# Extra bf16 matmuls into an unread PSUM bank where TensorE waits, in a four-layer gated attention and mixture kernel

### What is the reference?

```python
x = x + tanh(g_xattn[0]) * L0_xattn(layernorm(x), ctx)      # one head
x = x + tanh(g_ffn[0])   * L0_ffn(layernorm(x))             # quantised weights: qw in the kernel
x = x + tanh(g_xattn[1]) * L1_xattn(layernorm(x), ctx)      # one head
x = x + tanh(g_ffn[1])   * L1_ffn(layernorm(x))             # 16 experts, top 4, all computed
x = x + tanh(g_xattn[2]) * L2_xattn(layernorm(x), ctx)      # 16 heads of 8
x = x + tanh(g_ffn[2])   * L2_ffn(layernorm(x))             # 8 experts, top 2, rows sent to them
x = x + tanh(g_xattn[3]) * L3_xattn(layernorm(x), ctx)      # 16 heads of 8
x = x + tanh(g_ffn[3])   * L3_ffn(layernorm(x))             # 8 experts, top 2, rows sent to them
```

### Which lines change?

A helper issues n matmuls of the bf16 identity (weights) with 512 columns of the int8 weights of layer 0, `qw`, which stay in SBUF. They go to a PSUM bank that holds nothing that is still read. The helper is called before and after the bias row, at the end of steps 2 and 3 and after the last turned probabilities of the 16-head loops, after the wait at the start of `blocks_tensor`, around the second half's ranks, and ahead of the turn of block 9 in layer 2. `A.multi` is true in layers 2 and 3.

```diff
@@ heads_tensor, body
                     turn_probs(i, 1)
+                if (i := at(0)) is not None and i.t in (2, 3):
+                    keep_busy(pe, 5, 4)
+                if (i := at(5)) is not None and i.t == TILES - 1:
+                    keep_busy(pe, 22 if A.L == 2 else 10, 4)
                 step = route_step(at)
@@
+        def keep_busy(pe, n, bank):
+
+            for _ in range(n):
+                pe.matmul(ps[:, bank, :], ident16[:, :], qw[:, 0, :], start=True, stop=True)
+
         def att_row_tensor(pe, A, wo):
+            if A.L == 2:
+                keep_busy(pe, 11, 0)
             x_ready(pe, A.sub)
@@
                 pe.matmul(ps[:, 7, 0:P], ones[0:1, :], att_row[0:1, A.L, 1, :], start=A.L == 2, stop=True).then_inc(row_done, 1)
+                if A.multi:
+                    keep_busy(pe, 22 if A.L == 2 else 12, 6)
             pe.wait_ge(row_copied, A.L + 1)
@@
         def blocks_tensor(pe, B):
             L, W, nc_ = B.layer, B.wide, len(B.pieces)
             x_ready(pe, 2 * L + 1)
+            keep_busy(pe, 18, 5)
@@
             route_logits(pe, B, 1)
             if L == 3:
                 turn_expert(pe, 4)
+            else:
+                keep_busy(pe, 10, 5)
             rank_rows(pe, B, 1)
+            if L == 2:
+                keep_busy(pe, 10, 5)
             if L == 3:
@@
             for s in range(BLOCKS + 2):
+                if L == 2 and s + 1 == WHOLE:
+                    keep_busy(pe, 36, 5)
                 if s + 1 < BLOCKS:
                     turn_rows(s + 1)
```

### What does the profiler show before the change?

How to read it: one execution, slowest core, us unless ns; L and a number is a source line. 1 busy time by engine, 2 the same in 40 slices (tenths; PEclk the granted TensorE clock), 3 DMA queues, 4 the chain that set the end, 5 groups by cost and what they waited for, 6 DMA issues and landing times.

```text
span 741.2 us, 18707 instructions
## 1 busy us (share of the span) xinstructions
PE 584.1 (79%) x5772; PEld 486.9 (66%) x5775; DVE 527.9 (71%) x2055; ACT 389.5 (53%) x996; POOL 306.9 (41%) x367
## 2 busy tenths in 40 slices
PE   0885755967999999599985476996999858899980
PEld 0763434856799999467664376994666646899980
DVE  4797986879877777658888563785698875456671
ACT  0566865954344444266662164773666523767650
POOL 4857350000000000245651667666766436754442
PEclk9996576986999999769998577997899975999995
DMA  6116006000000000000000133543200022222423
GB/s 178 24 43 273 40 6 183 2 9 7 8 22 21 21 14 7 1 2 3 3 3 10 53 80 94 144 137 126 69 3 3 2 82 64 69 85 65 123 63 99
DMA packets 48112, 41.52 MB, mean 56 GB/s; under 512 B 12414, under 2 KB 42652, under 8 KB 47772
## 3 DMA queue, kind: packets, MB, share of 16 engines
q1 hardware_dynamic: 43420, 30.79, 14.5%
q0 software_dynamic: 4608, 9.68, 3.7%
HBM read 24.19 MB, written 16.24 MB: 55 GB/s over the span
## 4 chain that ended last, share of the span: by engine, by line
PE 60%; DVE 18%; issue 7%; POOL 6%; ACT 4%; DMA 3%; SPq 2%; POOLq 0%; DVEq 0%; ACTq 0%
PE ps L1842 11%; PE ps L1250 8%; PE ps L1852 5%; PE ps L777 4%; POOL expert_rows L1922 3%; PE ps L787 2%; PE ps L800 2%; PE ps L1269 2%; PE ps L1267 2%; PE ps L1268 2%; PE ps L825 2%; PE ps L793 2%; PE ps L830 1%; PE ps L1823 1%; PE ps L764 1%
## 5 line engine op out<-in xcount | busy, mean ns | idle before, releaser
L637 POOL TENSOR_SCALAR xn<-x,moments,rstd 128x128 f32<-128x128 f32 x32 | 25.4, 794 | 202.3 <-DVE rstd L628 200.7
L1842 PE MATMUL ps<-space,xT 128*128 128x128 f32 (+1 forms) x800 | 106.8, 283 | 0.0
L1842 PEld LDWEIGHTS ps<-space,xT 128*128 128x128 f32 (+1 forms) x800 | 99.2, 195 | 0.0
L1407 DVE SCALAR_TENSOR_TENSOR x<-ps,ew,x 128x128 f32<-128x128 f32 x272 | 76.4, 343 | 28.2 <-PE ps L1250 25.1
L1922 POOL DMA_INDIRECT expert_rows<-sent,slot x64 | 62.1, 970 | 63.3 <-DVE slot L1643 45.0
L1689 DVE TENSOR_TENSOR space<-sg,ps 128x256 f32<-128x256 f32 x120 | 41.3, 372 | 53.4 <-PE ps L1852 46.3
L1935 POOL DMA_INDIRECT expert_results<-space,b_to x62 | 59.4, 957 | 42.7 <-DVE b_to L1684 28.6
L1250 PE MATMUL ps<-w_dn,space 128*128 128x128 f32 x544 | 73.0, 282 | 4.4 <-DVE space L1423 4.4
L1250 PEld LDWEIGHTS ps<-w_dn,space 128*128 128x128 f32 x544 | 69.0, 193 | 10.1 <-DVE space L1423 5.3
L1302 ACT ACTIVATE space<-ps 128x512 f32<-128x512 f32 x64 | 38.2, 597 | 58.2 <-PE ps L1269 57.8
L1772 ACT COPY xT<-w_block 128x512 f32 (+1 forms) x80 | 55.9, 698 | 15.7 <-issue 11.6
(11 more groups left out here) (319 smaller groups left out, 1497.5 us busy)
## 6 DMA issues: line engine op xcount, KB each, us to landing
expert_rows<-w_block SPq DMA_DIRECT2D x2, 2700.0 KB, 11.3
space<-expert_rows SPq DMA_DIRECT2D x80, 67.5 KB
x_split<-expert_results SPq DMA_DIRECT2D x16, 256.0 KB, 3.6
w_block<-in_L_ffn_w_dram SPq DMA_DIRECT2D x2, 1024.0 KB, 7.2
space<-in_L_ffn_w_dram SPq DMA_DIRECT2D x32, 64.0 KB, 1.8
space<-in_L_ffn_W_dram SPq DMA_DIRECT2D x32, 64.0 KB, 2.2
space<-in_L_ffn_W_dram SPq DMA_DIRECT2D x8, 176.0 KB, 2.4
w_block<-in_L_ffn_w_dram SPq DMA_DIRECT2D x2, 512.0 KB, 9.8
```

The costliest lines, as they stand in the source:

```text
L1407: last = dve.scalar_tensor_tensor(x[:, t, :], ps[:, BANK_Y[g % 2], P * j:P * j + P], ew[:, t, bass.ds(n.n, 1)], x[:, t, :], ALU.mult, ALU.add)
L1842: last = pe.matmul(ps[0:size, bank[s % 2], P * c:P * c + P], b_w[:, s % 2, W * k + off:W * k + off + size], b_xT[:, s % 2, :], start=True, ...
```

### How fast was the old version?

| | |
|---|---|
| median of 3 runs | 743.96 us (742.63 to 745.58) |
| the profiled execution | 743.05 us, span 741.2 us |
| TensorE matmul busy | 584.1 us (79% of the span) |
| VectorE, ScalarE, GpSimd busy | 527.9, 389.5, 306.9 us |
| TensorE on the chain that ended last | 60% of the span |
| mean granted TensorE clock | 0.869 |

### What was predicted before the run?

TensorE at half clock was taken as the bound; 8 us from two loop heads, 4 and 1 from the third layer's routing and restart, 3 to 4 from the last routing made 16 to 17, taken as 15: 729 us, range 722 to 739.

### Faster or slower?

The edit saved 1.5% of the run time.

The changed kernel takes 732.53 us (median of 4 runs, 730.77 to 733.66), against 743.3 us for the kernel before on the same chip: 10.8 us less; the ratio is 0.9847, 95% interval 0.9824 to 0.987. The profiled executions have spans of 730.6 us and 741.2 us, and the mean granted TensorE clock rises from 0.869 to 0.914.

What follows compares the result with a forecast made beforehand.

Steps and rivals of the forecast that it cites:

- The cost of a dummy: Waits of TensorE: one 512-column matmul takes about 0.23 us at full clock; 22 are 5 us, about the wait they fill.
- The heads of the 16-head loops: Loop heads: TensorE's 13 of 17 us halve, giving 6.5, less 2 to 2.5 for dummies and waits: 4 us, twice.
- a single fall of the clock: Anywhere in the kernel: a gap may still let the clock fall once, so 15 us is taken instead of 16 to 17.
- The routing of layer 2: Third layer's routing: about 8 us of TensorE at low clock halve, 4 us less, within the 5 that GpSimd is free.
- The warm start of block 9: Ninth block, after the third layer's routing: its own restart at full clock gives 1 us more.
- The routing of the last layer: Last layer's routing: has the same form as the third layer's and gives 3 to 4 us.
- The sum: Whole kernel: the terms together give 16 to 17 us, taken as 15 in case the clock falls once.

### Why was the prediction right, and which of its terms were off?

- **What was at stake.** The forecast was 729 us with 722 to 739; measured were 732.53 us against 743.3 us on the same chip, 10.8 us less. The direction and the mechanism held: added 512-column matmuls whose result nobody reads (dummies) in the waits keep the granted clock up, and the real work behind the waits runs in about half the time. The main cause of the gain is that clock: with the same number of added matmuls, in the same places, but 16 columns wide instead of 512, the kernel took 741.47 us against 742.77 us for the kernel before, and the granted clock was 0.50 in the head of the first 16-head loop again. The Trainium skill, "TensorE: Matmul & The Clock Gate", Part 1, says that the throttled state is the default and that activity releases it; the traces agree, 0.50 from 308 us on with TensorE idle, 1.00 with it filled.
- **The cost of a dummy.** 0.23 us was taken from a real matmul of 512 columns; 22 of them took 4.85 us, 0.22 each. In a wait longer than they are, they don't delay the work behind it (the first turned tile starts at 311.16 us with the wide ones and at 311.26 with the 16-column ones); in a shorter one, as ahead of block 9 of layer 2, they stand in the way. The Trainium skill, "TensorE: Matmul & The Clock Gate", section "Wait — 56ns, not 53.3ns?", has 215.7 ns for 512 columns at full clock; the trace agrees, 7.77 us for 36 being 216 ns each.
- **The heads of the 16-head loops.** The forecast had 4 us for each. Measured from the traces: 4.4 us in layer 2, and 5.2 us between block 10 of layer 2 and the first sums of layer 3, of which 0.5 lie in the blocks. The term held for layer 2, where the head takes 18.53 us before, 18.49 with the 16-column dummies and 13.95 with the wide ones. In layer 3 it came out at 4.7 us for the head by itself, 18.56 to 13.90, but part of that is luck of the trace of before: with the 16-column dummies, which hold no clock, that head took 15.30 us, as the clock came back from 516 us instead of after 524. Against that execution the dummies gave 1.4 us.
- **Given back in the same loops.** The forecast set aside 1 to 2 us for a single fall of the clock. The step that was mis-sized is this allowance: the clock fell in both loops, from 389 to 393 us and from 580 to 591 us, and until the last sums or the first scatter the lead shrank by 1.4 and 1.6 us, 3 in all. In layer 2 this came again, 71.22 and 71.16 us from the first to the last tile's sums against 71.26, in two kernels that differ from the change only in the dummies ahead of block 9; in layer 3 those two took 73.15 and 73.04 us against 75.57, so the long lapse there belongs to this execution. With 4 and 5 more dummies in the two waits for the exponentials at the end of each loop both lapses went, the loops took 1.5 and 3.9 us less, and the kernel took 729.56 us, 3 us less than the change, with intervals that overlap; in its trace the clock fell in the routing of layer 2 instead and the gain of layer 2 was lost again. With the heads' dummies alone the kernel took 738.68 us, 4.1 us less than before; its two loops, 71.31 and 74.83 us, had such lapses too.
- **The routing of layer 2.** Forecast 4 us: GpSimd idles between its two halves of scatters, and halving TensorE's turning, logits and ranks moves the second half up. TensorE's own time for them went from 8.5 to 5.5 us. Measured 3.3 us: that half starts 428.03 - 421.70 = 6.3 us earlier, of which 3.0 were there at the end of the loop. GpSimd's idle time ahead of it, taken as 5 us in the forecast, was 4.31 us and is now 0.76, so a faster TensorE could bring little more here. With the loop heads' dummies left out this gain stayed, 3.4 us, and the kernel took 735.22 us.
- **The warm start of block 9.** Forecast 1 us, got 0.1. The step that failed is that these dummies lie in a wait: 36 of them take 7.77 us, and the wait, 9.76 us before, has shrunk once everything ahead of it is faster (6.65 us with no dummies there and all others in place). The rows are there before the dummies end, and the overrun took back what the clock gave. With 28 of them block 10 turned 1.1 us earlier after the scatter and a wait of 0.51 us was left, at full clock; the time, 732.38 us, cannot be told from that with 36. With none, the kernel took 735.04 us, about 2.5 us more; in its trace blocks 9 and 10 both ran at half clock, which accounts for some 1.5 us of that, and the rest is not explained.
- **The routing of the last layer.** Forecast 3 to 4 us, got 2.0 between the first scatters of the two halves, and 1.1 of that was lost before block 9. The step that failed is that this routing would go like that of layer 2: the clock was not held. It fell to 0.50 at 604 us, behind 28 dummies and while the narrow logit matmuls ran, and stayed there until 615 us; the 20 dummies that follow the logits and the ranks in layer 2 have no counterpart here. So the experts' weights were turned as slowly as before (six turns 1.41 us in both). In the three kernels that share these dummies (the loops' last waits filled too, 28 at block 9, none there) the clock fell in this routing as well, and the two first scatters came 1.1, 1.5 and 1.4 us closer together than before, so the term fell short there too; what makes the clock fall there was not isolated. The 1.1 us is in the chain of the changed kernel, where the rows of a scatter take 3.23 us to land. The same landing took 2.27 us with the loops' last waits filled, 3.00 us with 28 dummies at block 9 and 2.73 us with none, so it varies from one execution to the next; what makes it long was not tried.

These two lines are from the chain of the changed kernel: the dummies ahead of block 9 of layer 2, and the long landing in layer 3.

```profile
438.65 7.77 PE ps L858 x36
...
634.84 3.23 DMA expert_rows<-sent,slot
```

- **The sum.** 15 us were forecast; in the two profiled executions the terms came to 4.4 + 5.2 from the heads with the blocks between, 3.3 and 2.0 from the routings, 0.1 at block 9, less 3.0 for the lapses, less 1.1 for the landing and 0.3 at the end: 10.6 us, the difference of the two spans.

### What carries over to other kernels?

In this kernel a wait of some microseconds ahead of a stretch of TensorE work was paid twice, as the wait and as slow work after it, 18.5 us for a head that takes 13.9 at full clock; wide matmuls on data that is at hand, into a bank that nobody reads, bought 10.8 us of 743 here. Count such fillers from the wait as it will be once the earlier fillers have moved everything up, and rather leave a short wait: with 28 ahead of block 9 a wait of 0.51 us was left and the clock stayed up, with 36 the block started 1.1 us later. Look at the granted clock of the new trace for lapses that are longer than before, as the gain of one stretch was partly given back at the next one with narrow matmuls and a short wait. Read a stretch in more than one trace before a term is called confirmed: the same head without held clock took 18.56, 16.17 and 15.30 us in three kernels.

### What did the runs show of the hardware that was not expected?

In the loop of layer 2 the clock fell within a wait of only 1.31 us, and the same wait behind the same logit matmuls left it at full speed in the kernel before. The lines are from TensorE's timelines, first of the kernel before, then of the changed one:

```profile
391.06 1.86 PE L1535 MATMUL ps<-gate_w,xT 128*128 128x16 f32 x16
394.22 0.66 PE L777 MATMUL ps<-const,prob 128*128 128x128 f32 x4 [1.31 <-ACT prob L686]
```

```profile
386.63 1.86 PE L1548 MATMUL ps<-gate_w,xT 128*128 128x16 f32 x16
389.80 1.11 PE L777 MATMUL ps<-const,prob 128*128 128x128 f32 x4 [1.31 <-ACT prob L686]
```

What stands before the fall both times in the changed kernel is a run of 16-column matmuls, which the profile counts as busy, and then the wait. In layer 3 the kernel before has the fall as well, about 1 us after the end of its wait of 1.31 us:

```profile
594.00:596.00 2.00, 2.00 (x51) 1.62 (x44) 1.15 (x5) 0.35 (x1) 0.00 (x0) 0.54 0.03 8
```

The Trainium skill, "TensorE: Matmul & The Clock Gate", Part 1, says that the gate judges activity on a clock of its own that doesn't start with the kernel, so where work falls in it matters; two equal waits with two outcomes, and block 9's slow start of one block in one kernel and two in another, agree with that. That this is the reason was not isolated by a run. Nor was it tried why, with both loops' lapses filled, the clock fell at 410 us in the routing instead, although 18 dummies ran at full clock from 402 to 406 us.
